# Scatters spread over a longer ring, a row list made in steps, and two phases joined in one iteration

**Profile.** How to read it: one execution, slowest core, us unless ns; L and a number is a source line. 1 busy time by engine, 2 the same in 40 slices (tenths; PEclk the granted TensorE clock), 3 DMA queues, 4 the chain that set the end, 5 groups by cost and what they waited for, 6 DMA issues and landing times.

```text
span 534.0 us, 14762 instructions
## 1 busy us (share of the span) xinstructions
PE 485.8 (91%) x3329; PEld 395.7 (74%) x3330; DVE 434.7 (81%) x2015; ACT 329.9 (62%) x692; POOL 365.2 (68%) x419
## 2 busy tenths in 40 slices
PE   2599999999999999999787998999999999999992
PEld 2477676676776766766554897999999999999992
DVE  5889999999999999999865678777777777777762
ACT  1467877877877778778565555555555555555550
POOL 3236888888888888888844676466566566665664
PEclk9989999999999999999989999999999999999997
DMA  9923243233333233311134232333222232332110
GB/s 227 277 80 100 75 113 110 85 111 104 89 111 100 87 116 97 93 39 38 43 87 94 69 91 82 91 97 87 77 80 80 82 82 82 83 88 71 36 40 15
DMA packets 68978, 48.17 MB, mean 90 GB/s; under 512 B 9011, under 2 KB 64567, under 8 KB 68928
## 3 DMA queue, kind: packets, MB, share of 16 engines
q1 hardware_dynamic: 58976, 29.73, 22.5%
q0 software_dynamic: 8448, 17.52, 9.5%
q10 hardware_dynamic: 1504, 0.35, 0.3%
HBM read 29.42 MB, written 18.66 MB: 90 GB/s over the span
## 4 chain that ended last, share of the span: by engine, by line
PE 46%; POOL 28%; issue 15%; DVE 6%; ACT 2%; DMA 1%; DVEq 0%; POOLq 0%; SPq 0%; ACTq 0%
POOL table L439 15%; POOL pow_out L422 9%; PE ps_h L608 6%; PE ps_h L610 6%; PE ps_h L609 6%; PE ps_a L622 5%; PE ps_f L622 5%; PE ps_g L622 5%; PE ps_u L622 5%; PE ps_x L597 3%; POOL rows L427 2%; POOL rows L436 1%; ACT hidden L718 1%; PE ps_g L543 1%; PE ps_f L503 1%
## 5 line engine op out<-in xcount | busy, mean ns | idle before, releaser
L465 POOL DMA_INDIRECT out_dram<-result,token x136 | 135.1, 993 | 52.9 <-issue 28.2
L439 POOL DMA_INDIRECT table<-rows,index x128 | 130.5, 1020 | 37.7 <-issue 35.1
L759 ACT ACTIVATE hidden_q<-ps_h,b_col 128x512 f32<-128x512 f32 x136 | 93.4, 687 | 94.2 <-PE ps_h L610 94.2
L718 ACT ACTIVATE hidden<-ps_h,b_col 128x512 f32<-128x512 f32 x128 | 85.1, 696 | 37.9 <-PE ps_h L533 37.6
L422 POOL TENSOR_TENSOR pow_out<-pow_in,minus_half 128x8 f32<-128x8 f32 x32 | 53.4, 1670 | 30.4 <-DVE pow_in L899 29.8
L531 PE MATMUL ps_h<-x2hat_hi,w_hi 128*128 128x512 f32 x128 | 57.2, 447 | 10.6 <-issue 5.4
L608 PE MATMUL ps_h<-yhat_hi,w_hi 128*128 128x512 f32 x136 | 65.0, 478 | 1.5 <-issue 0.9
L503 PEld LDWEIGHTS ps_f<-adj_t,xhat 128*128 128x128 f32 x256 | 32.6, 199 | 33.0 <-issue 30.7
L610 PE MATMUL ps_h<-yhat_hi,w_lo 128*128 128x512 f32 x136 | 53.9, 396 | 0.0
L609 PE MATMUL ps_h<-yhat_lo,w_hi 128*128 128x512 f32 x136 | 53.5, 393 | 0.0
L532 PE MATMUL ps_h<-x2hat_lo,w_hi 128*128 128x512 f32 x128 | 51.5, 403 | 0.0
(11 more groups left out here) (140 smaller groups left out, 1170.9 us busy)
## 6 DMA issues: line engine op xcount, KB each, us to landing
rows_b<-table SPq DMA_DIRECT2D x136, 69.5 KB, 1.9
x_in<-in_x_dram SPq DMA_DIRECT2D x32, 256.0 KB, 3.2
adj_in<-in_adj_dram SPq DMA_DIRECT2D x32, 256.0 KB, 3.7
out_dram<-result,token POOLq DMA_INDIRECT x136, 2.3
wd_sb<-in_L_ffn_Wd_dram SPq DMA_DIRECT2D x4, 512.0 KB, 8.0
table<-rows,index POOLq DMA_INDIRECT x128, 2.6
table<-filler SPq DMA_DIRECT2D x9, 69.5 KB
bd_all<-in_L_ffn_bd_dram SPq DMA_DIRECT2D x1, 512.0 KB, 6.2
```

Of the source, the lines that this page charges most:

```text
L439: pool.indirect_dma_start(table, bass.IndirectOffsetOnAxis(ap=index[:, g.slot, t:t + 1], axis=0), rows[:, g.slot, t], None).then_inc(scatt ...
L465: pool.indirect_dma_start(out_rows, bass.IndirectOffsetOnAxis(ap=token[:, q.slot, t:t + 1], axis=0), result[:, q.slot, t], None, bounds_ch ...
L718: act.activation(hidden[:, c], ps_h[c % 2][:], ACT.Gelu, bias=b1_col[:, c:c + 1]).then_inc(h_sb, 1)
L759: act.activation(hidden_q[:, q.slot2, c], ps_h[c % 2][:], ACT.Gelu, bias=b1_col[:, c:c + 1]).then_inc(bh_sb, 1)
```

**Starting point.**

- median of 3 runs: 537.0 us (535.34 to 537.55)
- profiled execution: 535.9 us, span 534.0 us, granted clock 0.983
- TensorE matmul busy: 485.8 us (91%)
- VectorE, GpSimd, ScalarE busy: 434.7, 365.2, 329.9 us
- scatters to the table, 128: 1020 ns of one, 35.1 us of idle before them in all
- stores of the output, 136: 993 ns of one
- power for x and degrees, 32: 1670 ns of one
- 80 to 120 us of the span: TensorE 37.9, VectorE 37.5, GpSimd 34.5, ScalarE 30.6 us busy
- 260 to 270 us: TensorE 6.3, VectorE 7.3, ScalarE 3.6 us busy; granted clock 0.84
- 270 to 280 us and 280 to 300 us: TensorE 8.3 and 16.0 us busy
- first matmul of an expert: starts at 295.60 us

**Task.**

```python
def gnn(node_features, adj_matrix, W, b):            # B = 128, N = 128
    d = power(sum(adj_matrix, -1), -0.5);  d = where(isinf(d), 0, d)
    norm_adj = adj_matrix * d[:, :, None] * d[:, None, :]
    return relu(einsum('bnm,bmo->bno', norm_adj, einsum('bnf,of->bno', node_features, W) + b))

def ffn(x, W1, b1, Wg, bg, Wd, bd):                  # C = 128, HID = 512, E = 8
    H = gelu(x @ W1 + b1)
    probs = softmax(H @ Wg + bg);  assign = argmax(probs)
    out = sum over e of where(assign == e, probs[:, e] * (H @ Wd[e] + bd[e]), 0)

x = x + gnn(layernorm(x), adj, ...)
x = x + ffn(layernorm(x), ...)                       # 16384 tokens
```

**Modification.** The table rows are kept in a ring of 12 groups instead of 6, and the scatters run on a schedule of their own: ten in three iterations of the first phase instead of twelve, five in each of the first four of the second, then one in each until all 128 are out. The stores lag by up to four quads and catch up at five in an iteration. x's statistics move from the head of the iteration to a place behind the degrees, in the iteration before. Of the four xhat tiles VectorE makes two instead of three, ScalarE the others. The first list uses 22 groups instead of 24 and is made in 16 steps over four iterations; the second in 14 steps over four. One joined iteration with an order of its own takes the place of the three shared ones. The first phase's loops on VectorE, GpSimd and SyncE, and GpSimd's and SyncE's in the second phase, are written out in full.

```diff
-DVE_TILES = 3
+DVE_TILES = 2
+UR = 12
-EARLY_GROUPS = 24
+EARLY_GROUPS = 22
+JOIN = GROUPS + 1
+STORE_LAG = 4
...
+def scattered_by(c):
+    even = 10 * (min(c, JOIN - 1) - 3) // 3
+    joined = 5 * max(0, min(c - JOIN + 1, STORE_LAG))
+    return max(0, min(TILES - E, even + joined + max(0, c - JOIN + 1 - STORE_LAG)))
+
+def stored_by(q):
+    done = next(n for n in itertools.count() if scattered_by(JOIN + n) == TILES - E)
+    return max(0, min(TILES, T * q, T * (min(q, done) - STORE_LAG + 1) + (T + 1) * max(0, q - done)))
...
-        rows = sb("rows", [P, UA, T, ROW])
+        rows = sb("rows", [P, UR, T, ROW])
-        index = sb("index", [P, UA, T], I32)
+        index = sb("index", [P, UR, T], I32)
...
+            for n in range(UB, QUADS):                     # SyncE
+                q = Step(UB, 0, n)
+                if n == EARLY_QUADS - 4:
                     fill(sp, range(E))
+                if n == EARLY_QUADS:
                     sp.wait_ge(listed, 2)
+                    sp.wait_ge(fill_in, 16 * (1 + E))
+                    table_written(sp, GROUPS)
+                sp.wait_ge(res_ok, T * (n - UB + 1))
+                load_tiles(sp, q, range(T))
...
+            def number(g):                                 # GpSimd
+                s = g.n % UR
+                pool.wait_ge(scattered[s], 16 * T * (g.n // UR))
+                pool.tensor_tensor(rows[:, s, :, C_TOK], rows[:, s, :, C_TOK], ring_tokens[:], ALU.add
+                                   ).then_inc(numbered, 1)
+            def scatter(tile):
+                n, t = divmod(tile, T)
+                if t == 0:
+                    pool.wait_ge(row_ok, n + 1)
+                    after(pool, numbered, n - UR + 1)
+                pool.indirect_dma_start(table, bass.IndirectOffsetOnAxis(ap=index[:, n % UR, t:t + 1], axis=0),
+                                        rows[:, n % UR, t], None).then_inc(scattered[n % UR], 16)
+            for c in range(A_FIRST, JOIN):
+                if g := group(0, c + 1):
                     powers1(g)
+                if g := group(0, c - 1):
                     powers2(g)
+                for tile in range(scattered_by(c - 1), scattered_by(c)):
+                    scatter(tile)
+                if UR <= c + 1 < GROUPS:
+                    number(Step(UA, 0, c + 1))
...
+            for q in range(QUADS + 1):
+                for tile in range(scattered_by(JOIN + q - 1), scattered_by(JOIN + q)):
+                    scatter(tile)
+                for tile in range(stored_by(q - 1), stored_by(q)):
+                    store(tile)
...
+            def join(g30, g31, q0, q1):                    # TensorE
+                x2_transposes(g31)
+                gate(g30)
+                logits(g30)
+                hidden_chunk(g31, 0)
+                hidden_chunk(g31, 1)
+                yhat_transposes(q0)
+                ranks(g30)
+                hidden_chunk(g31, 2)
+                hidden_chunk(g31, 3)
+                hidden_b(q0, 0)
+                yhat_transposes(q1)
+                gate(g31)
+                hidden_b(q0, 1)
+                logits(g31)
+                hidden_b(q0, 2)
+                hidden_b(q0, 3)
+                ranks(g31)
             phase_a(pe, body)
-            both(body, body_b)
+            pe.wait_ge(listed, 1)
+            join(group(0, GROUPS - 2), group(0, GROUPS - 1), quad(0, 0), quad(0, 1))
             phase_b(pe, body_b)
...
+            def x_statistics(g):                           # VectorE
+                dve.wait_ge(x_load[g.slot], 16 * (g.nth + 1))
+                for t in range(T):
+                    last = dve.bn_stats(bn[:, T + t], x_in[:, g.slot, t])
+                last.then_inc(x_stat, 1)
...
-                if far:
-                    dve.wait_ge(x_load[far.slot], 16 * (far.nth + 1))
-                    for t in range(T):
-                        last = dve.bn_stats(bn[:, T + t], x_in[:, far.slot, t])
...
+            def list_early(c, i):
+                if EARLY_GROUPS + 4 <= c < EARLY_GROUPS + 7:
+                    list_part(1 + 5 * (c - EARLY_GROUPS - 4) + i, 0, EARLY_QUADS, False)
+            def body(c):
...
-                if isinstance(k, int) and c == GROUPS - 1:
-                    make_list(0, EARLY_QUADS, False)
                 if two:
                     low2(two)
+                list_early(c, 1)
                 if far:
                     degrees(far)
+                list_early(c, 2)
+                if far:
+                    x_statistics(far)
+                list_early(c, 3)
                 choose_and_normalize(three, nxt, one)
+                list_early(c, 4)
+            def join(g29, g30, g31, q0, q1, q2):
+                number_rows(g29)
+                low2(g31)
+                choose_and_normalize(g30, None, None)
+                low_part(q0)
+                normalize_b(q1)
+                number_rows(g30)
+                low_part(q1)
+                choose_and_normalize(g31, None, None)
+                normalize_b(q2)
+                probability(q0)
+                add_bias(q0)
+                number_rows(g31)
```

More of the change, by code:

```diff
@@ L15 @@
+import itertools
 from contextlib import ExitStack
@@ L240, in moe_gnn_kernel @@
         numbered = sem("numbered")
-        scattered = [sem(f"scattered{s}") for s in range(UA)]
+        scattered = [sem(f"scattered{s}") for s in range(UR)]
         list_step = sem("list_step")
@@ L288, in phase_a @@
                 body(0, c)
[L290 to L294, removed]
         def phase_b(eng, body):
-            for c in range(GROUPS + 4 - JOIN, B_LOOP):
+            for c in range(1, B_LOOP):
                 body(0, c)
@@ L322, in table_written @@
         def table_written(eng, groups):
-            for s in range(UA):
-                eng.wait_ge(scattered[s], 16 * T * len(range(s, groups, UA)))
+            for s in range(UR):
+                eng.wait_ge(scattered[s], 16 * T * len(range(s, groups, UR)))
         def tile_start(eng, n, t):
@@ L426, in powers2 @@
                 pool.wait_ge(stat, g.n + 3)
[L427 removed]
+                pool.tensor_tensor(rows[:, g.n % UR, :, C_RSTD], pow_in[:, 0:T], minus_half[:, 0:T], ALU.pow
                                    ).then_inc(pow2, 1)
[L430 to L437, removed]
[L438 to L443 removed]
+            def number(g):
[12 more added lines that the diff above has]
+                if g := group(0, c + 1):
                     powers1(g)
[L445 removed]
+                if g := group(0, c - 1):
                     powers2(g)
[L447 to L449 removed]
+                for tile in range(scattered_by(c - 1), scattered_by(c)):
+                    scatter(tile)
+                if UR <= c + 1 < GROUPS:
+                    number(Step(UA, 0, c + 1))
+                if c == 0:
                     pool.wait_ge(ffn_in, 16 * 4)
@@ L453, in _, with store @@
             last_token = pool.to_reg(TOKENS - 1)
[L455 to L477, removed]
+            def store(tile):
+                slot, t = tile // T % UB, tile % T
+                pool.wait_ge(res_ok, tile + 1)
+                pool.indirect_dma_start(
+                    out_rows, bass.IndirectOffsetOnAxis(ap=token[:, slot, t:t + 1], axis=0),
+                    result[:, slot, t], None, bounds_check=last_token, oob_is_err=False,
+                ).then_inc(stored[slot], 16)
+            for q in range(QUADS + 1):
[3 more added lines that the diff above has]
+                    store(tile)
             for s in range(UB):
@@ L587, in body @@
                     hidden_chunk(two, 3)
-                if three and not (isinstance(k, int) and c >= JOIN):
+                if three:
                     ranks(three)
@@ L795, in body_b, with join @@
                     gelu_b(cur, 3)
+            def join(g30, g31, q0, q1):
+                x2_copy(g31)
+                logits_copy(g30)
+                gelu(g31, 0)
+                gelu(g31, 1)
+                yhat_copy(q0)
+                gelu(g31, 2)
+                gelu(g31, 3)
+                gelu_b(q0, 0)
+                yhat_copy(q1)
+                logits_copy(g31)
+                gelu_b(q0, 1)
+                tanh(q0)
+                copy_bias(q0, 0)
+                copy_bias(q0, 1)
+                gelu_b(q0, 2)
+                gelu_b(q0, 3)
             phase_a(act, body)
-            both(body, body_b)
+            act.wait_ge(listed, 1)
+            act.wait_ge(bd_in, 16)
+            join(group(0, GROUPS - 2), group(0, GROUPS - 1), quad(0, 0), quad(0, 1))
             phase_b(act, body_b)
@@ L804, in _ @@
             dve.wait_ge(const_pool, 2)
-            dve.tensor_copy(rows[:, 0, :, C_TOK], seed_tok[:])
+            dve.tensor_copy(rows[:, :, :, C_TOK], seed_tok[:])
             dve.tensor_copy(tile_no[:], tile_no_i[:])
@@ L843, in x1_tile @@
                     if one:
-                        return dve.bn_stats(bn[:, t], rows[:, one.slot, t, 0:D])
-                if far:
```

(108 more changed lines are left out.)

99 lines of the change are left out of this document (23 added, 76 removed).

**Estimate beforehand.** A closed cycle of TensorE and ScalarE was to bound the first phase, and TensorE the expert phase. First phase, first list, join and second list gave 537 - 2 - 5 - 2.5 - 1.5 = 526 us; predicted 525 us, range 515 to 532.

**Outcome.** Change in run time: +1.7%.

The changed kernel takes 545.57 us (median of 4 runs, 544.58 to 548.04) against 537.23 us: a ratio of 1.017, with a 95% interval of 1.0125 to 1.0214. It is slower by 1.7%, where 525 us were forecast. The profiled execution is the slowest of the four, at 548.04 us.

A forecast was written before the change was run, and what follows sets the result against it.

The forecast's parts named there:

- The step on the first phase: First phase, some 28 iterations: scatter, VectorE and TensorE changes together were to gain 0.5 to 5 us, taken as 2 us.
- VectorE's 0.4 us wait for the power: First phase, VectorE waiting for GpSimd's power: the change was to remove this 0.4 us from an iteration.
- circle of TensorE and ScalarE: First phase: chunk 0, first to last gelu, gate, mix, logits, chunk 0 again; claimed to take 7.90 to 8.05 us.
- TensorE's wait for x2hat_lo: First phase, before TensorE's first hidden matmul: a wait of 0.28 us that could go, leaving 7.79 us.
- xhat's wait for the shift: First phase, ScalarE: 0.14 us in which xhat waited for the shift, claimed to go.
- the second tile: First phase, ScalarE: the added xhat tile between its gelus, claimed to cost 0.25 to 0.40 us.
- the 0.4 us by which VectorE would bound the gain: First phase: if GpSimd and VectorE alone bounded it, some 28 iterations would shrink by 0.4 us, 11 us in all.
- the list that is made in one piece: First list, in an iteration of 13.0 us instead of 8.1: spreading it was claimed to be worth about 5 us.
- the short join: Between the phases: one joined iteration for three mixed ones, removing part of TensorE's idle, claimed to gain 2 to 3 us.
- The second list: Expert phase: spreading this list too was claimed to gain 1 to 2 us.
- The way to slower: Written-out streams or delayed scatters and stores starve powers or result buffers, 0.3 us in some 60 iterations: about 544 us; slower 0.03.

**Why the prediction was wrong.**

**The main cause.** The change closed the first phase into a circle of VectorE and ScalarE, and lengthened that circle at two places. VectorE adds agg (the mixed and rectified features of a group) to x, takes the row statistics, writes the input of GpSimd's power, does x2hat_lo (the low part of the rows of the second layer norm), the degrees and, newly, x's statistics, and then makes the scale and shift of the first layer norm; ScalarE makes xhat tiles (the rows of the first layer norm) from them, newly two, then a gelu and the relus that give the next agg. The 25 steady iterations went from 8.06 to 8.30 us. With x's statistics put back ahead of the wait for agg, and all else as changed, the kernel took 533.9 us instead of 545.6 us, and 7.87 us in an iteration; with the one xhat tile given back to VectorE alone, 535.6 us and 7.92 us. Either is enough to bring the kernel a little under the 537 us of before (ratios 0.993 and 0.996), so this circle is the largest single loss, 10.0 to 11.7 us. The two were not tried together. Against the kernel before, the 25 iterations lost only 6.0 us, as the rest of the change gains there: with the statistics put back they take 196.8 us instead of 201.4 us, a gain of 4.6 us, where 0.5 to 5 us in 28 iterations were forecast.

**The step on the first phase.** The prediction said that VectorE's 0.4 us wait for the power would be filled, that a circle of TensorE and ScalarE would set the pace at 7.90 to 8.05 us, and that 2 us would be gained. The wait for the power did vanish. But 0.78 us of statistics moved from a place ahead of agg to one between agg and the shift. In the kernel before, agg was ready first, and VectorE came to it late: the relus that make agg end at 145.06 us, the statistics start at 144.95 us, and the sum of agg and x starts 0.67 us behind the relus. From the timelines of ScalarE and of VectorE before:

```profile
143.93 1.13 ACT L704 ACTIVATE agg<-ps_u,dinv 128x128 f32<-128x128 f32 x4
```

```profile
144.95 0.87 DVE L849 BATCH_NORM_STATS2 bn<-x_in 128x6 f32<-128x128 f32 x4
145.73 0.68 DVE L853 TENSOR_TENSOR rows<-agg,x_in 128x512 f32<-128x512 f32 x1
```

With one xhat tile moved from VectorE to ScalarE, VectorE is done sooner and agg comes later, and at their old place the statistics run while agg is being made. With them put back, all else as changed, the relus end at 152.22 us and the sum starts at 152.25 us:

```profile
151.08 1.14 ACT L719 ACTIVATE agg<-ps_u,dinv 128x128 f32<-128x128 f32 x4
```

```profile
151.38 0.87 DVE L870 BATCH_NORM_STATS2 bn<-x_in 128x6 f32<-128x128 f32 x4
152.25 0.69 DVE L898 TENSOR_TENSOR rows<-agg,x_in 128x512 f32<-128x512 f32 x1
```

The prediction looked at the wait that the statistics would fill, and not at the wait for agg that the same change opens at the place that they leave: in the changed kernel VectorE waits 0.67 us for agg in each iteration (13.4 us in 20). It also failed to see that the wait to be filled was mostly a consequence of GpSimd being full; with the statistics back, the wait for the power is 0.12 us in an iteration, where it was 0.42 us, since GpSimd is through with its three or four scatters and waits for the power's input instead (17.3 us in 20 iterations).

**The size of the circle that was named.** The circle of TensorE and ScalarE was put at 7.90 to 8.05 us. It is what is left when the statistics are put back at the head of the iteration: there TensorE's gate waits for the last gelu and ScalarE's xhat no longer waits for the shift. Its calm iterations take 7.74 to 7.78 us with three scatters in them and about 7.9 us with four. The mis-sized term is TensorE's wait for x2hat_lo, taken as the 0.28 us that the profile shows before its first hidden matmul. A busy bar of a matmul reaches past the start of the next one, and the idle is counted from its end. From start to start, the logit transposes and the first hidden matmul are 0.89 us apart before (140.32 to 141.21), and 0.36 us in a calm iteration with the statistics put back (155.56 to 155.92), so the wait was worth 0.53 us. The other terms were about right: xhat's wait for the shift, put at 0.14 us, was 0.18 us (from gelu to xhat 0.76 us before and 0.58 us in that run), and the second tile, put at 0.25 to 0.40 us, took 0.37 us. Then 8.07 - 0.53 - 0.18 + 0.37 = 7.73 us. One figure of the prediction does not follow from its own terms: the 0.4 us by which VectorE would bound the gain are less than the 0.4, 0.08 and 0.26 us that it takes off VectorE, 0.74 us in all. The forecast did not rest on it.

**The first list and the join.** The prediction gave 5 us for the list that is made in one piece and 2 to 3 us for the short join. Measured from the x2hat transposes of group 28 to those of group 31, where the list stood, and from there to the yhat transposes of quad 3: 5.5 us and 3.1 us. The steps of the list are not free where they were put: the five iterations with and around them take 2.2 us more than the others (43.1 us against 5 x 8.17). Most of the steps too lie between agg and the shift; that this is what they cost was not tried by itself.

**The second list.** A gain of 1 to 2 us was forecast, and 4.7 us were lost between the transposes of quads 3 and 8. The prediction gave the spreading a price and did not ask for the moment of the last step. It stood at the end of VectorE's sixth iteration, TensorE asks for it at the head of its seventh, and TensorE was ahead: 4.14 us of idle, then 5.2 us with a granted clock of 0.50, the lower of the two levels (1.2 GHz), with 0.43 us from one 512-column matmul to the next instead of 0.23. The Trainium skill (TensorE: Matmul & The Clock Gate, Wait — 56ns, not 53.3ns?) has 426.7 ns for the lower clock and 215.7 ns for the full one, start to start; this trace agrees on the first (0.43 us), and is a little slower on the second (0.23 us). With the same steps finished one iteration earlier the kernel took 539.1 us, 6.5 us less, and that stretch 2.1 us less than before the change: the forecast gain was there, and the last step's place took it.

**What was not foreseen at all.** GpSimd's closing drain, its last instruction, went from 3.0 to 9.2 us, nearly the whole of the 6.3 us that the changed kernel takes longer from the last quad's transposes to its end. The issue of the last store ends at 535.27 us (534.29 + 0.98), the drain starts at 536.8 us, and the span ends at 546.3 us. The Trainium skill (Perfetto Trace Analysis, Sequencer-only Instruction (DRAIN, etc)) says that the profiler starts such an instruction when its semaphores are satisfied, and ends it when its execution is complete. By that the 9.2 us are its own execution and not a wait for the stores' semaphores; the trace agrees so far as it shows no DMA traffic in it. Four things change nothing in it: the loops of the kernel before written out (537.5 us, drain 3.0 us), twelve semaphores for the scatters instead of six in that kernel (537.7 us, 3.0 us), the small addition on GpSimd that the change had dropped put back into the changed kernel (545.5 us, 9.2 us), and a ring of ten groups there instead of twelve (545.8 us, 9.2 us). With GpSimd's old order of scatters and stores on the new ring the drain is 3.3 us and the kernel took 542.2 us. The order of scatters and stores makes the drain long; how, stays open.

**The way to slower.** The prediction named starved powers or result buffers, 0.3 us in each of some 60 iterations. That gave 544 us, close to the 545.6 us measured, and this is luck, as the mechanism was another. The loss in the first phase was 0.24 us an iteration, but GpSimd stood idle for VectorE's input there (17.0 us in 20 iterations); the expert phase, but for the place of the second list, kept its pace, 6.78 us in a quad against 6.80 us.

**The sum.** From the changed kernel's 545.6 us, 11.7 us for the place of the statistics, 6.5 us for the second list and 6.2 us for the drain leave 521 us, an estimate: no kernel with the whole change and a short drain was run. The first two undone together gave 527.0 us, ratio to before 0.983 (0.981 to 0.985), where 527.4 us were to be expected. So the parts of the change that the prediction counted on do bring about what it said (its sum was 526 us); three costs that it had at zero or with the wrong sign took it all back.

**What to carry to other kernels.**

Work that is moved into a wait has two ends: price also what it would cover where it stands once the rest of the change is in, and check whether the wait comes from an engine that the same change relieves. When a list is split into steps, look at the last step against the first reader, not at the work in the steps. And look behind the last store: the end of a stream can cost as much as a phase.

**What was not expected of the hardware.**

GpSimd's drain has a few fixed lengths: 9216 ns to the nanosecond in the changed kernel and in all six variants with its schedule, wherever the drain began between 515.8 and 536.8 us; 3009 and 3017 ns in the three kernels with the old schedule and the ring of six, and 3336 ns with the old schedule and the ring of twelve. It goes with the order in which the indirect DMAs were issued, and not with the number of semaphores that they signal, nor with an arithmetic instruction between the last ones.
